# First attention of a four-layer kernel: the row maximum is subtracted by GpSimd before the transposes, and ScalarE exponentiates out of the transposed bank

## The chip, the cores and the metric

The kernel runs on one core of one Trainium2 chip. The metric is device time in microseconds (us), the median of several runs. Lower is better. A core has TensorE (PE, matmuls; its weight loads are listed as PEld), VectorE (DVE), ScalarE (ACT), GpSimd (POOL) and SyncE (SP, which starts the DMAs here). They run side by side and wait for each other on semaphores. Each takes its own instructions in the order of its program.

## The reference

Four layers in a row on an input of 32 x 32 positions with 128 channels: a neighbourhood attention, a routed attention with a 5 x 5 convolution, a banded attention with a mixture of 8 experts, and a full attention with another mixture. The change is in the first layer only. After a group norm it computes

```python
attn = jnp.einsum('bnijd,bniajcd->bnijac', q * scale, k_nb)      # 8 heads of 16, 7 x 7 neighbours
attn = attn + jnp.transpose(bias, (0, 1, 3, 2, 4))[None]
attn = jax.nn.softmax(attn.reshape(b, nh, h, w, k * k), axis=-1)
out = jnp.einsum('bnijac,bniajcd->bnijd', attn, v_nb)
out = out @ proj_w.T + proj_b
```

## The kernel before, in words

The 1024 positions are 8 tiles (t) of 128 tokens, four image rows each. A tile attends to ten image rows, 320 keys; the first and the last tile to seven rows, 224 keys. A table that holds the relative bias, and a huge negative number outside the 7 x 7 window, turns this dense block into the neighbourhood. With 8 heads (h) there are 64 units of work, numbered n = 8t + h and called heads below.

All engines walk through the same steps s = 0, 1, 2, ... with a fixed lag for each kind of work, written out by hand. On PE (`first_attention`, lines 1058 to 1094) step s holds, in this order: the output work of an older tile, the scores of head s (128 tokens by 320 keys, one of four PSUM banks), the transposes of head m = s - 5 (three blocks of 128 keys, into bank 4 or 5 by turns, line 1076), and, when (s - 7) % 4 is 3, the product with the values for four heads (24 matmuls at line 933, the helper `mm`). DVE (lines 1672 to 1695) adds the table to the scores in PSUM, stores the negated sum in SBUF (`arena`) and takes the row minimum into `nmx`, in one instruction of line 1690. ACT (lines 756 to 766) then exponentiates the stored scores in place with `nmx` as bias (line 762, head s - 2). PE transposes these probabilities, and they are copied from PSUM to `pT`: odd heads by ACT (line 727), even heads by DVE (line 1657); `by_act` and `N0_ACT = 2` decide it. A transpose waits until its bank has been copied, and the product with the values waits for the four copies.

The output work of a tile runs behind its heads (`output_steps` on ACT, `output_products` on PE, `normalise` on DVE). With t the tile: ACT copies the product with the values from PSUM (`vsb`, line 738, step 8t + 15); PE transposes it back (line 1047, step 8t + 16); DVE divides by the sum of the probabilities (lines 1665 and 1666, step 8t + 17); PE turns the result (line 1056, step 8t + 18); ACT copies this (`oT`, line 732, step 8t + 19); PE multiplies it with the projection (step 8t + 20); DVE adds it to the residual (line 1677, step 8t + 21). On PE output work comes first in its step. On ACT it comes last in its step (line 766), behind the exponential and the copy of that step.

POOL makes the masked queries of each tile (`split_stacks`, line 537: one instruction of 1024 columns for a tile, two buffers). When all eight are made it goes on to small sums of weights and biases for the second layer (lines 593 to 608), rounds off the low part of the convolution weights (`convw_low`, line 610), waits for the last score reduction, clears the padded image `kvpad` (line 613), and takes the root for the second group norm (line 617).

Of the kernel before, what the change touches and what calls it, by code (L numbers as in the profile page):

```python
# [15 lines left out]
ALU = mybir.AluOpType  # L16
# [14 lines left out]
HEADS = T * NH8  # L31
N0_EXP, N0_T, N0_V = 2, 5, 7
N1_ROW, N1_TURN, N1_EXP, N1_V = 5, 8, 9, 10
# [7 lines left out]
CONV_PASSES = 3 * 25  # L41
N0_ACT = 2
RADIUS = 32
# [14 lines left out]
def by_act(m, every):  # L58

    return (m % every == every - 1) if every > 0 else (m % -every != -every - 1)  # L60


def act_copies(n, every):

    return n // every if every > 0 else n - n // -every

VEC = {}  # L70
for _name, _cols in (("n0_q_b", 4), ("n0_k_b", 4), ("n1_q_b", 4), ("n1_k_b", 4), ("L0_conv_proj_b", 1),
# [40 lines left out]
    "values_copied": [("n0_vc", T), ("n1_vc", T)],  # L112
    "queries_split": [("n0_qm", T), ("n1_qm", T), ("n2_qm", T)],
    "scores_ps": [("n0_s", HEADS), ("n1_s", HEADS), ("n2_s", T * NH4), ("n3_s", T)],
# [3 lines left out]
    "turned_p_ps": [("n0_pt", HEADS), ("n2_pt", T)],  # L118
    "turned_p_act": [("n0_pta", act_copies(HEADS, N0_ACT)), ("n2_pta", T)],
    "turned_p_dve": [("n0_ptd", HEADS - act_copies(HEADS, N0_ACT))],  # L120
    "with_values_ps": [("n0_pv", HEADS // 4), ("n1_pv", HEADS // 4), ("n2_pv", T), ("n3_pv", 2 * T)],
# [32 lines left out]
def build(nc, A, out):  # L154
    with ExitStack() as ctx:
# [211 lines left out]
        def n0_w(t):  # L367
            k0, k1 = n0_keys(t)
            return k1 - k0
# [16 lines left out]

        def copied(eng, name, m, every):

            if by_act(m, every):
                eng.wait_ge(*at(f"{name}_pta", act_copies(m + 1, every)))  # L390
            else:
                eng.wait_ge(*at(f"{name}_ptd", m + 1 - act_copies(m + 1, every)))

        block = ctx.enter_context(nc.Block())
# [32 lines left out]
        def _(pool):  # L427
# [96 lines left out]

            def split_stacks(name):

                for t in range(T):
                    if t == 0:
                        pool.wait_ge(*at(f"{name}_st", 16))
                    if name == "n1" and t == T - 1:  # L530
                        token_root("ln1", 0)
                    if name == "n0" and t >= 2:
                        pool.wait_ge(*at("n0_s", NH8 * (t - 1)))
                    if name == "n1" and t >= Q_COPIES:
                        pool.wait_ge(*at("n1_ts", NH8 * (t - Q_COPIES + 1)))
                    dst, mask = (qr[:, t % 2], mask2) if name == "n0" else (q1[t % Q_COPIES], mask2n)
                    pool.tensor_tensor(dst.rearrange("p (g a) n -> p g a n", a=2),  # L537
                                       qst[:, :, P * t:P * t + P].unsqueeze(2).broadcast_to([P, 4, 2, P]),
                                       mask[:, :].unsqueeze(1).unsqueeze(3).broadcast_to([P, 4, 2, P]),
                                       ALU.mult).then_inc(S(f"{name}_qm"), 1)  # L540
                    pool.wait_ge(*at(f"{name}_qm", t + 1))
                    if name == "n1":
                        if t == 0:
                            pool.wait_ge(*at("kvpad_ready", 2))
                            pool.tensor_tensor(kv_low, kvpad.rearrange("p r w -> p (r w)"), kv_high[:, :].bitcast(F32),
                                               ALU.subtract).then_inc(S("kv_low"), 1)
                            pool.wait_ge(*at("kv_low", 1))
                        if t >= 2:
                            pool.wait_ge(*at("n1_pv", 2 * (t - 1)))
                        if t == 0:  # L550
                            pool.wait_ge(*at("topi_ready", 1))
                            pool.wait_ge(*at("l1_v", 2))
                        for j in range(KV):

                            r = pool.value_load(topi[t:t + 1, j:j + 1], min_val=0, max_val=T - 1)
                            pool.tensor_tensor(vfil[:, t % 2, j:j + 1, :], vaug[:, bass.ds(r, 1), :],  # L556
                                               ones[:, 0:1].unsqueeze(2).broadcast_to([P, 1, VW]),
                                               ALU.mult).then_inc(S("v_gathered"), 1)
                            pool.wait_ge(*at("v_gathered", KV * t + j + 1))

# [30 lines left out]
            link(pool.memset(kv_high[:, :].bitcast(F32), 0.0))  # L591
            split_stacks("n0")
            pool.wait_ge(*at("fold_turned", 2))
# [7 lines left out]
            for a in range(2):  # L601
# [6 lines left out]
            pool.wait_ge(*at("bias_fold", 2))  # L608
            pool.wait_ge(*at("conv_w_high", 1))
            pool.tensor_tensor(convw_low[:, :, :], convw[:, :, :], convw_high[:, :, :].bitcast(F32),  # L610
                               ALU.subtract).then_inc(S("conv_w_low"), 1)
            pool.wait_ge(*at("n0_sr", HEADS))
# [3 lines left out]
            pool.wait_ge(*at("ones_cols", 2))  # L616
            root("g", 1, gv[:, :], grs[:, :], 1)

            split_stacks("n1")
            token_root("ln2", 0)  # L620
# [71 lines left out]
        def _(act):  # L692
# [28 lines left out]

            def evac_pT(name, m, w):

                act.wait_ge(*at(f"{name}_pt", m + 1))
                if m >= 8:
                    act.wait_ge(*at(f"{name}_pv", (m - 8) // 4 + 1))
                act.activation(pT[:, m % 8, 0:w], ps[:, 4 + m % 2, 0:w], ACT.Copy).then_inc(S(f"{name}_pta"), 1)

            def o_copy(name, t, bank, rows=P):
# [201 lines left out]
        def _(pe):  # L931
# [595 lines left out]
        def _(dve):  # L1527
# [123 lines left out]

            def evac_pT(name, m, w):

                dve.wait_ge(*at(f"{name}_pt", m + 1))
                if m >= 8:
                    dve.wait_ge(*at(f"{name}_pv", (m - 8) // 4 + 1))
                dve.tensor_copy(pT[:, m % 8, 0:w], ps[:, 4 + m % 2, 0:w]).then_inc(S(f"{name}_ptd"), 1)

            def normalise(name, t, bank, nh, hd, step=None):
# [12 lines left out]
            for s in range(HEADS + N0_V + 17):  # L1672
# [10 lines left out]
                if s < HEADS:  # L1683
# [4 lines left out]
                    if t >= 3 and h == 0:  # L1688
# [3 lines left out]
                                             ALU.add, ALU.min, nmx[:, t, h:h + 1]).then_inc(S("n0_sr"), 1)  # L1692
                m = s - N0_T
# [418 lines left out]
```

## Time and profile before

| | |
|---|---|
| median of 3 runs | 535.54 us (535.5 to 537.57) |
| span of the profiled execution | 539.7 us |
| PE busy in the span | 482.6 us, 89% |
| DVE busy | 313.4 us, 58% |
| ACT busy | 243.4 us, 45% |
| POOL busy | 132.9 us, 25% |
| first attention, first scores to last projection | 39.7 to 100.4 us |

Busy time is the sum of an engine's instructions. The profiled execution's span is the time from its first to its last instruction; it is longer than the median of the timed runs by 4.2 us. A row of the timeline gives start, length, engine, line, operation, output and inputs, and in brackets how long the engine had stood idle before it and what ended that. A row with xN merges N instructions. Matmul ends are modelled.

### The profile page before, as it was taken

To read this page: it belongs to the slowest core of one execution; us is meant where nothing else is said; L and a number is where in the kernel's file an instruction comes from. 1 tells how busy PE (TensorE), PEld (TensorE's weight loads), DVE (VectorE), ACT (ScalarE), POOL (GpSimd) and SP (SyncE) were. 2 spreads that over 40 slices of the span, in tenths; PEclk is the share of its full clock that TensorE was granted. 3 is DMA by queue.
4 is the path that set the end of the run, shared out by engine and by line. 5 is a ranking of instruction groups with operands and counts; after the bars stand their busy time and mean duration, and the time that the engine had idled before them with its cause. 6 is when DMAs were issued, how large, how long until landed. Compare 5 with 4: busy or idle time off the path is not lost.

```text
span 539.7 us, 9856 instructions
## 1 busy us (share of the span) xinstructions
PE 482.6 (89%) x3723; PEld 360.1 (67%) x3723; DVE 313.4 (58%) x830; ACT 243.4 (45%) x473; POOL 132.9 (25%) x187
## 2 busy tenths in 40 slices
PE   4988999795999999975886899999999999979994
PEld 3276676433677677763575789999998444567983
DVE  3858787478856668828366742233216531367367
ACT  0838877173355555640263495444440223310630
POOL 7622236004413323213331321112003300021000
PEclk9999999799799999997799699999999958979998
DMA  8000000000000000034000001111112000000001
GB/s 292 4 2 2 1 2 1 1 2 1 1 1 2 1 1 2 2 130 182 2 1 2 19 1 41 40 39 40 40 40 58 1 0 0 2 0 0 2 1 39
DMA packets 4680, 13.49 MB, mean 25 GB/s; under 512 B 466, under 2 KB 1562, under 8 KB 4250
## 3 DMA queue, kind: packets, MB, share of 16 engines
q1 hardware_dynamic: 4634, 12.86, 7.0%
q8 instruction: 30, 0.49, 0.4%
q14 instruction: 16, 0.13, 0.1%
HBM read 12.34 MB, written 0.52 MB: 24 GB/s over the span
## 4 chain that ended last, share of the span: by engine, by line
PE 75%; DVE 14%; ACT 4%; issue 3%; POOL 2%; DMA 1%; DVEq 1%; POOLq 0%; ACTq 0%
PE ps L933 68%; PE ps L1076 3%; DVE tabs L1568 2%; PE ps L943 2%; DVE st L1552 1%; PE ps L1056 1%; POOL rstd L463 1%; DVE arena L1690 1%; DMA xT<-in_xT_dram 1%; DVE oK L1666 1%; ACT arena L812 1%; DVE nmx L1830 1%; DVE arena L1827 1%; DVEq L1716 1%; PE ps L1047 1%
## 5 line engine op out<-in xcount | busy, mean ns | idle before, releaser
L933 PE MATMUL ps<-kr,qr 128*128 128x512 f32 (+3 forms) x328 | 92.8, 399 | 6.1 <-DVE kr L1717 2.4
L933 PEld LDWEIGHTS ps<-kr,qr 128*128 128x128 f32 x328 | 61.1, 193 | 22.8 <-issue 6.5
L847 ACT ACTIVATE arena<-ps,first 128x512 f32<-128x512 f32 x64 | 42.6, 689 | 38.5 <-PE ps L933 38.5
L933 PEld LDWEIGHTS ps<-fw,arena 128*128 128x128 f32 x512 | 58.3, 192 | 0.6
L933 PE MATMUL ps<-fw,arena 128*128 128x128 f32 x512 | 58.3, 275 | 0.0
L1786 DVE TENSOR_REDUCE nmx<-ps 128x1 f32<-128x512 f32 x64 | 43.8, 686 | 22.2 <-PE ps L933 21.7
L799 ACT ACTIVATE pT<-ps 128x512 f32<-128x512 f32 x64 | 38.3, 598 | 39.9 <-PE ps L933 39.3
L1905 DVE SCALAR_TENSOR_TENSOR aK<-ps,cw,aK 128x128 f32<-128x128 f32 x64 | 18.0, 344 | 63.4 <-PE ps L933 63.4
L463 POOL TENSOR_TENSOR rstd<-ve,nhalf 128x4 f32<-128x4 f32 x14 | 14.2, 1016 | 102.2 <-DVE ve L1561 102.1
L933 PE MATMUL ps<-kr 128*128 128x512 f32 x76 | 37.4, 582 | 1.0 <-ACT kr L910 1.0
L1690 DVE CUSTOM_DVE_ANT_0 arena<-ps,tabs 128x320 f32<-128x320 f32 (+1 forms) x64 | 28.8, 459 | 14.7 <-PE ps L933 14.7
L933 PE MATMUL ps<-pT,tabs 128*32 128x128 f32 (+2 forms) x576 | 35.6, 295 | 0.7 <-ACT pT L799 0.7
L762 ACT ACTIVATE arena<-arena,nmx 128x320 f32<-128x320 f32 (+1 forms) x64 | 32.2, 534 | 1.9 <-DVE nmx L1690 1.9
L1076 PE MATMUL ps<-ident,arena 128*64 128x128 f32 (+2 forms) x176 | 30.3, 277 | 1.1 <-ACT arena L762 0.5
L933 PE MATMUL ps<-first 128*128 128x256 f32 x98 | 30.2, 464 | 1.1 <-ACT arena L750 0.7
L715 ACT ACTIVATE pT<-ps,lowbias,islow 128x512 fp32r<-128x512 f32 x32 | 24.6, 778 | 12.8 <-PE ps L933 10.9
L556 POOL TENSOR_TENSOR tabs<-vaug,ones 128x151 f32<-128x151 f32 x32 | 14.3, 447 | 64.5 <-PE ps L933 36.7
L933 PEld LDWEIGHTS ps<-kr 128*128 128x128 f32 x76 | 16.3, 221 | 19.3 <-issue 16.3
L933 PEld LDWEIGHTS ps<-first 128*128 128x128 f32 x98 | 22.2, 237 | 4.8 <-ACT arena L750 0.9
L537 POOL TENSOR_TENSOR qr<-fw,mask 128x1024 fp32r<-128x1024 f32 x8 | 15.2, 1895 | 40.6 <-PE ps L933 35.8
L933 PEld LDWEIGHTS ps<-pT,tabs 128*32 128x32 f32 (+2 forms) x576 | 18.3, 111 | 6.6 <-issue 2.0
L933 PE MATMUL ps<-kv_high,convw_high 128*128 128x512 f32 x50 | 22.1, 442 | 0.0
(311 smaller groups left out, 937.2 us busy)
## 6 DMA issues: line engine op xcount, KB each, us to landing
fw<-in_m_w_dram SPq DMA_DIRECT2D x2, 2048.0 KB, 10.3
fw<-in_m_w_dram SPq DMA_DIRECT2D x16, 256.0 KB, 3.0
convw<-in_convw_dram SPq DMA_DIRECT2D x1, 1600.0 KB, 10.5
rows<-in_rows_dram SPq DMA_DIRECT2D x1, 584.0 KB, 6.1
xT<-in_xT_dram SPq DMA_DIRECT2D x1, 512.0 KB, 3.6
out_dram<-aK SPq DMA_DIRECT2D x2, 256.0 KB, 2.3
w<-in_w_dram SPq DMA_DIRECT2D x1, 448.0 KB, 6.9
late<-in_late_dram SPq DMA_DIRECT2D x1, 360.0 KB, 10.9
```

Of the source, the lines that this page charges most:

```text
L463: pool.tensor_tensor(dst, src, nhalf[:, 0:n], ALU.pow).then_inc(S(f"{name}_root"), 1)
L537: pool.tensor_tensor(dst.rearrange("p (g a) n -> p g a n", a=2), qst[:, :, P * t:P * t + P].unsqueeze(2).broadcast_to([P, 4, 2, P]), mask[ ...
L556: pool.tensor_tensor(vfil[:, t % 2, j:j + 1, :], vaug[:, bass.ds(r, 1), :], ones[:, 0:1].unsqueeze(2).broadcast_to([P, 1, VW]), ALU.mult). ...
L715: act.activation(pT[:, u % 4, :].bitcast(F32R), ps[:, u % 4, :], ACT.Identity, bias=lowbias[:, layer, a, k:k + 1], scale=islow[:, low:low ...
L762: act.activation(v, v, ACT.Exp, bias=nmx[:, t, h:h + 1], scale=-1.0).then_inc(S("n0_p"), 1)
L799: act.activation(pT[:, u % 8, :], ps[:, 4 + u % 2, :], ACT.Exp).then_inc(S("n1_p"), 1)
L847: act.activation(hid(e)[:, c // 2, HALF * (c % 2):HALF * (c % 2) + HALF], ps[:, c % 4, :], func, bias=col("L2_ffn_b1", FC * e + c // 2)).t ...
L933: return pe.matmul(dst, lhsT, rhs, start=start, stop=stop, skip_group_check=True)
L1076: ins = pe.transpose(ps[0:n, 4 + m % 2, P * j:P * j + P], arena_s(m // NH8)[:, m % NH8, P * j:P * j + n], ident[:, :])
L1690: dve.tensor_tensor_reduce(arena_s(t)[:, h, 0:w], ps[:, s % 4, 0:w], tab[:, h, :, :].rearrange("p l j -> p (l j)"), -1.0, FMAX, ALU.add, A ...
L1786: dve.tensor_reduce(nmx[:, s // NH8, s % NH8:s % NH8 + 1], ps[:, s % N1_S, :], AX.X, ALU.max, negate=True).then_inc(S("n1_nmx"), 1)
L1905: dve.scalar_tensor_tensor(acc[:, t, :], ps[:, 4 + 2 * (e % 2) + t // 4, P * (t % 4):P * (t % 4) + P], cw[:, t, e:e + 1], acc[:, t, :], AL ...
```

## The change

GpSimd subtracts `nmx` from the stored scores of each head, in place. The transposes then turn these shifted (still negated) scores. ScalarE reads the transposed bank, exponentiates with scale -1 and writes `pT`. So ScalarE runs one instruction for each head where it ran one and a half, VectorE copies nothing into `pT`, and GpSimd gets 64 new instructions. The queries are now masked in two instructions of 512 columns for each tile, placed between the subtractions. `N0_ACT`, `by_act`, `copied` and both `evac_pT` go. The small sums, `convw_low` and `kvpad` on GpSimd come behind the last subtraction, the root ahead of `kvpad`, and `convw_low` last. `split_stacks("n1")` becomes `second_queries()` with the same work.

```diff
+            def first_queries(t):
+                if t >= 2:
+                    pool.wait_ge(*at("n0_s", NH8 * (t - 1)))
+                for a in range(2):
+                    pool.tensor_scalar(qr[:, t % 2].rearrange("p (g a) n -> p g a n", a=2)[:, :, a, :],
+                                       qst[:, :, P * t:P * t + P], mask2[:, a:a + 1], None,
+                                       ALU.mult).then_inc(S("n0_qm"), 1)
+            def first_attention_shifts():
+                pool.wait_ge(*at("n0_st", 16))
+                first_queries(0)
+                first_queries(1)
+                for n in range(HEADS):
+                    t, h = divmod(n, NH8)
+                    if h == 0 and 1 <= t < T - 1:
+                        first_queries(t + 1)
+                    v = arena_s(t)[:, h, 0:n0_w(t)]
+                    pool.wait_ge(*at("n0_sr", n + 1))
+                    pool.tensor_scalar(v, v, nmx[:, t, h:h + 1], None, ALU.subtract).then_inc(S("n0_less"), 1)
...
-            split_stacks("n0")
+            first_attention_shifts()
             pool.wait_ge(*at("fold_turned", 2))
...
-            pool.wait_ge(*at("conv_w_high", 1))
-            pool.tensor_tensor(convw_low[:, :, :], convw[:, :, :], convw_high[:, :, :].bitcast(F32),
-                               ALU.subtract).then_inc(S("conv_w_low"), 1)
+            root("g", 1, gv[:, :], grs[:, :], 1)
             pool.wait_ge(*at("n0_sr", HEADS))
             pool.memset(kvpad[:, :, :], 0.0).then_inc(S("kvpad_zero"), 1)
...
-            root("g", 1, gv[:, :], grs[:, :], 1)
-            split_stacks("n1")
+            pool.wait_ge(*at("conv_w_high", 1))
+            pool.tensor_tensor(convw_low[:, :, :], convw[:, :, :], convw_high[:, :, :].bitcast(F32),
+                               ALU.subtract).then_inc(S("conv_w_low"), 1)
+            second_queries()
...
             for s in range(HEADS + N0_V + 17):
-                n = s - N0_EXP
-                if 0 <= n < HEADS:
-                    t, h = divmod(n, NH8)
-                    act.wait_ge(*at("n0_sr", n + 1))
-                    v = arena_s(t)[:, h, 0:n0_w(t)]
-                    act.activation(v, v, ACT.Exp, bias=nmx[:, t, h:h + 1], scale=-1.0).then_inc(S("n0_p"), 1)
                 m = s - N0_T
-                if 0 <= m < HEADS and by_act(m, N0_ACT):
-                    evac_pT("n0", m, P * len(n0_tiles(m // NH8)))
+                if 0 <= m < HEADS:
+                    w = P * len(n0_tiles(m // NH8))
+                    act.wait_ge(*at("n0_pt", m + 1))
+                    if m >= 8:
+                        act.wait_ge(*at("n0_pv", (m - 8) // 4 + 1))
+                    act.activation(pT[:, m % 8, 0:w], ps[:, 4 + m % 2, 0:w], ACT.Exp, scale=-1.0).then_inc(S("n0_p"), 1)
                 output_steps("n0", s - N0_V)
...
-                            pe.wait_ge(*at("n0_qm", t + 1))
+                            pe.wait_ge(*at("n0_qm", 2 * (t + 1)))
...
-                        pe.wait_ge(*at("n0_p", m + 1))
+                        pe.wait_ge(*at("n0_less", m + 1))
                         if m >= 2:
-                            copied(pe, "n0", m - 2, N0_ACT)
+                            pe.wait_ge(*at("n0_p", m - 1))
...
-                        for i in range(4):
-                            copied(pe, "n0", m - 3 + i, N0_ACT)
+                        pe.wait_ge(*at("n0_p", m + 1))
...
-                if 0 <= m < HEADS and not by_act(m, N0_ACT):
-                    evac_pT("n0", m, P * len(n0_tiles(m // NH8)))
```

## Rows read from the trace of the kernel before

**Rows 1.** The page: its head, and busy time by engine.
```profile
span 539.7 us, 9856 instructions
PE 482.6 (89%) x3723; PEld 360.1 (67%) x3723; DVE 313.4 (58%) x830; ACT 243.4 (45%) x473; POOL 132.9 (25%) x187
```

**Rows 2.** Windows: stretch, its length, busy time (instructions) by engine, TensorE clock, DMA.
```profile
57.00:64.50 7.50, 7.26 (x87) 5.31 (x85) 6.00 (x24) 5.93 (x14) 1.91 (x2) 1.00 0.01 2
...
284.00:288.00 4.00, 3.04 (x26) 2.69 (x25) 2.00 (x10) 2.67 (x9) 0.00 (x0) 1.00 0.02 4
...
300.00:304.00 4.00, 3.83 (x17) 3.43 (x18) 2.31 (x6) 2.25 (x3) 0.90 (x1) 0.50 0.22 64
```

**Rows 3.** Waits, 42 to 97 us: who waited for whom, sum, times, longest.
```profile
PEld ps L1056 <- DVE oK L1666: 3.1, 7, 0.5
```

**Rows 4.** Timeline of one tile period: start, length, engine, line, operation.
```profile
56.52 0.49 PE L1076 MATMUL ps<-ident,arena 128*128 128x128 f32 x3
...
57.05 0.49 ACT L727 ACTIVATE pT<-ps 128x384 f32<-128x384 f32 x1 [0.56 <-PE ps L1076]
...
57.43 1.00 ACT L762 ACTIVATE arena<-arena,nmx 128x320 f32<-128x320 f32 x2
...
59.52 0.27 ACT L732 ACTIVATE oT<-ps 128x128 f32<-128x128 f32 x1
...
59.76 0.49 PE L1076 MATMUL ps<-ident,arena 128*128 128x128 f32 x3
...
59.98 0.30 PEld L933 LDWEIGHTS ps<-oT,first 128*128 128x128 f32 x2
...
63.13 0.38 ACT L738 ACTIVATE vsb<-ps 128x256 f32<-128x256 f32 x1
63.25 0.49 PE L1076 MATMUL ps<-ident,arena 128*128 128x128 f32 x3
...
63.57 0.20 PEld L1047 LDWEIGHTS ps<-ident,vsb 128*128 128x128 f32 x2
```

**Rows 5.** Timeline, end of the first attention: from ACT's two output copies to PE.
```profile
97.51 0.38 ACT L738 ACTIVATE vsb<-ps 128x256 f32<-128x256 f32 x1 [0.85 <-PE ps L933]
97.94 0.20 PEld L1047 LDWEIGHTS ps<-ident,vsb 128*128 128x128 f32 x2 [0.76 <-ACT vsb L738]
...
99.38 0.28 ACT L732 ACTIVATE oT<-ps 128x128 f32<-128x128 f32 x1 [1.48 <-PE ps L1056]
99.70 0.40 PEld L933 LDWEIGHTS ps<-oT,first 128*128 128x128 f32 x2 [0.56 <-ACT oT L732]
```

**Rows 6.** ACT's groups by form: busy us, mean ns; exponential and copy out of PSUM.
```profile
L799 ACT ACTIVATE pT<-ps 128x512 f32<-128x512 f32 x64 | 38.3, 598 | 39.9 <-PE ps L933 39.3
...
L885 ACT ACTIVATE pT<-ps 128x512 f32<-128x512 f32 x16 | 9.6, 597 | 17.5 <-PE ps L933 17.4
```

**Rows 7.** POOL's groups by form: busy us, mean ns of one, idle before.
```profile
L484 POOL TENSOR_SCALAR qr<-fw 128x512 fp32r<-128x512 f32 x8 | 4.9, 621 | 57.4 <-PE ps L933 57.4
L649 POOL TENSOR_SCALAR bT<-nT,first 128x1024 f32<-128x1024 f32 x4 | 4.8, 1200 | 3.1 <-ACT nT L698 3.1
...
L565 POOL TENSOR_TENSOR aK<-aK,rows 128x512 f32<-128x512 f32 x2 | 2.6, 1278 | 3.5 <-DVE tabs L1568 3.5
...
L613 POOL MEMSET tabs<- 128x1296 f32 x1 | 1.2, 1187 | 3.7 <-DVE nmx L1690 3.7
...
L602 POOL TENSOR_SCALAR lowbias<-b_fold,islow 128x4 f32<-128x4 f32 x2 | 0.5, 270 | 0.2
```

**Rows 8.** Timeline, start of the first attention: ACT's first exponentials, first transposes of three blocks.
```profile
40.67 1.98 ACT L762 ACTIVATE arena<-arena,nmx 128x224 f32<-128x224 f32 x5 [1.93 <-DVE nmx L1690]
...
46.43 0.52 PE L1076 MATMUL ps<-ident,arena 128*128 128x128 f32 x3 [0.29 <-DVE pT L1657]
```

**Rows 9.** Timeline behind the first attention: the convolution's low weights, root, norm, second queries.
```profile
82.74 7.05 POOL L610 TENSOR_TENSOR convw_low<-convw,convw_high 128x3200 fp32r<-128x3200 f32 x1
...
104.36 0.57 POOL L463 TENSOR_TENSOR grs<-gv,nhalf 128x1 f32<-128x1 f32 x1 [9.54 <-DVE gv L1545]
104.97 1.00 DVE L1548 TENSOR_SCALAR nT<-xT,gm,grs 128x512 f32<-128x512 f32 x2 [0.75 <-POOL grs L463]
...
124.92 1.89 POOL L537 TENSOR_TENSOR qr<-fw,mask2n 128x1024 fp32r<-128x1024 f32 x1 [19.99 <-DVE fw L1623]
```

**Rows 10.** Timeline at 304 us: a POOL instruction beside a DVE instruction with two SBUF inputs.
```profile
304.29 2.23 POOL L649 TENSOR_SCALAR cT<-nT,first 128x1024 f32<-128x1024 f32 x1
304.33 1.28 DVE L1885 TENSOR_TENSOR kr<-bT,kr 128x1024 fp32r<-128x1024 f32 x1 [2.02 <-POOL bT L649]
```

More of the change, by code:

```diff
@@ L31 @@
 HEADS = T * NH8
-N0_EXP, N0_T, N0_V = 2, 5, 7
+N0_T, N0_V = 5, 7
 N1_ROW, N1_TURN, N1_EXP, N1_V = 5, 8, 9, 10
@@ L41 @@
 CONV_PASSES = 3 * 25
-N0_ACT = 2
 RADIUS = 32
@@ L55 @@
 COMBINE = [(i, k) for part in range(2) for i in range(2) for k in range(SC // 2 * part, SC // 2 * (part + 1))]
[L58 to L65, printed above, removed]
 VEC = {}
@@ L112 @@
     "values_copied": [("n0_vc", T), ("n1_vc", T)],
-    "queries_split": [("n0_qm", T), ("n1_qm", T), ("n2_qm", T)],
+    "queries_split": [("n0_qm", 2 * T), ("n1_qm", T), ("n2_qm", T)],
     "scores_ps": [("n0_s", HEADS), ("n1_s", HEADS), ("n2_s", T * NH4), ("n3_s", T)],
@@ L118 @@
     "turned_p_ps": [("n0_pt", HEADS), ("n2_pt", T)],
-    "turned_p_act": [("n0_pta", act_copies(HEADS, N0_ACT)), ("n2_pta", T)],
-    "turned_p_dve": [("n0_ptd", HEADS - act_copies(HEADS, N0_ACT))],
+    "turned_p_act": [("n2_pta", T)],
+    "less_maximum": [("n0_less", HEADS)],
     "with_values_ps": [("n0_pv", HEADS // 4), ("n1_pv", HEADS // 4), ("n2_pv", T), ("n3_pv", 2 * T)],
@@ L385, in hid @@
             return arena[:, 4096 * (e % 2):4096 * (e % 2) + 4096].rearrange("p (c n) -> p c n", c=FC)
[L387 to L392, printed above, removed]
         block = ctx.enter_context(nc.Block())
@@ L523, in small_consts @@
                 pool.wait_ge(*at("w3_sums", 1))
-            def split_stacks(name):
+            def first_queries(t):
[5 more added lines that the diff above has]
+                                       ALU.mult).then_inc(S("n0_qm"), 1)
@@ L527, in split_stacks, with second_queries @@
+            def second_queries():
                 for t in range(T):
                     if t == 0:
-                        pool.wait_ge(*at(f"{name}_st", 16))
-                    if name == "n1" and t == T - 1:
+                        pool.wait_ge(*at("n1_st", 16))
+                    if t == T - 1:
                         token_root("ln1", 0)
-                    if name == "n0" and t >= 2:
-                        pool.wait_ge(*at("n0_s", NH8 * (t - 1)))
-                    if name == "n1" and t >= Q_COPIES:
+                    if t >= Q_COPIES:
@@ L535, in split_stacks @@
                         pool.wait_ge(*at("n1_ts", NH8 * (t - Q_COPIES + 1)))
-                    dst, mask = (qr[:, t % 2], mask2) if name == "n0" else (q1[t % Q_COPIES], mask2n)
-                    pool.tensor_tensor(dst.rearrange("p (g a) n -> p g a n", a=2),
+                    pool.tensor_tensor(q1[t % Q_COPIES].rearrange("p (g a) n -> p g a n", a=2),
                                        qst[:, :, P * t:P * t + P].unsqueeze(2).broadcast_to([P, 4, 2, P]),
-                                       mask[:, :].unsqueeze(1).unsqueeze(3).broadcast_to([P, 4, 2, P]),
-                                       ALU.mult).then_inc(S(f"{name}_qm"), 1)
@@ L541, in split_stacks @@
[L541 to L559, printed above, removed]
@@ new lines, in second_queries @@
+                                       mask2n[:, :].unsqueeze(1).unsqueeze(3).broadcast_to([P, 4, 2, P]),
+                                       ALU.mult).then_inc(S("n1_qm"), 1)
+                    pool.wait_ge(*at("n1_qm", t + 1))
+                    if t == 0:
+                        pool.wait_ge(*at("kvpad_ready", 2))
+                        pool.tensor_tensor(kv_low, kvpad.rearrange("p r w -> p (r w)"), kv_high[:, :].bitcast(F32),
+                                           ALU.subtract).then_inc(S("kv_low"), 1)
+                        pool.wait_ge(*at("kv_low", 1))
@@ new lines, in second_queries @@
+                    if t >= 2:
+                        pool.wait_ge(*at("n1_pv", 2 * (t - 1)))
+                    if t == 0:
+                        pool.wait_ge(*at("topi_ready", 1))
+                        pool.wait_ge(*at("l1_v", 2))
+                    for j in range(KV):
+                        r = pool.value_load(topi[t:t + 1, j:j + 1], min_val=0, max_val=T - 1)
+                        pool.tensor_tensor(vfil[:, t % 2, j:j + 1, :], vaug[:, bass.ds(r, 1), :],
+                                           ones[:, 0:1].unsqueeze(2).broadcast_to([P, 1, VW]),
+                                           ALU.mult).then_inc(S("v_gathered"), 1)
+                        pool.wait_ge(*at("v_gathered", KV * t + j + 1))
@@ L720, in _ @@
             stack_highs("n0", 0)
[L722 to L727, printed above, removed]
             def o_copy(name, t, bank, rows=P):
@@ L1650, in _ @@
             evac_values("n0_v_ps", "n0_v", (0, 1, 2), vaug_heads, row("L0_conv_v_b"), (0, 1, 2))
[L1652 to L1657, printed above, removed]
             def normalise(name, t, bank, nh, hd, step=None):
@@ L1692, in _ @@
                                              ALU.add, ALU.min, nmx[:, t, h:h + 1]).then_inc(S("n0_sr"), 1)
-                m = s - N0_T
-                if 0 <= m < HEADS and not by_act(m, N0_ACT):
-                    evac_pT("n0", m, P * len(n0_tiles(m // NH8)))
             dve.wait_ge(*at("n0_add", T))
```

## The prediction, made before the changed kernel had run

> **What bounds the kernel now.** I read the page first: PE is busy 89% of the span, no other engine over 58% [rows 1]. Then the windows, cut at the period of a tile. From 49 to 87 us the first attention repeats itself every 7.5 us, eight heads each. In such a window PE is busy 7.26 of 7.50 us at full clock, DVE 6.00, ACT 5.93, POOL 1.91 [rows 2]. So PE sets the pace here, and neither of the two engines from which work is taken does. What PE loses is seen in the waits: it stands 3.1 us in 7 places, 0.44 us each, in front of line 1056, for DVE's division [rows 3]. Last I read the timeline of one tile, for the order in which ACT and PE meet [rows 4]. There the reader should look at the two output copies of ACT, `oT` at 59.52 and `vsb` at 63.13. Each starts before the transposes of its own step (59.76 and 63.25), and PE goes straight on to what needs it: 0.22 us later to the projection, 0.32 us later to the transposes of line 1047.
>
> **What ScalarE's part costs.** An exponential out of PSUM takes 598 ns for 512 columns where a copy takes 597 [rows 6], so one of 384 columns costs what the copy of 384 does, 0.49 us [rows 4]. ACT gets lighter: 8 x 0.49 for the heads of a tile and 0.65 for the outputs, 4.6 us against 5.93. But its order changes. Before, in step 8t+15 the head to be copied is m = 8t+10 and in step 8t+19 it is 8t+14. Both are even, so DVE copied them, and ACT had only an exponential of an already reduced head in front of its output copy. Now ACT exponentiates every head out of the bank, ahead of the output copy of the same step. This wait for the transposes of that very step is new; queued behind it is the output copy, and PE waits for that with the first instruction of its next step. PE and ACT take turns where they overlapped.
>
> The price, from the start of a step's transposes: 0.53 us until ACT can read the bank (56.52 to 57.05), 0.38 until ACT's next instruction starts behind one of 0.49 (57.05 to 57.43) [rows 4]; then the output copy and its way to PE. For `vsb` that is 0.43 (97.51 to 97.94), for `oT` 0.32 (99.38 to 99.70) [rows 5].
> - `vsb`: 0.53 + 0.38 + 0.43 = 1.34 us from transposes to line 1047, before 0.32 (63.25 to 63.57) [rows 4]: +1.02.
> - `oT`: 0.53 + 0.38 + 0.32 = 1.23 us to the projection, before 0.22 (59.76 to 59.98) [rows 4]: +1.01.
>
> Nothing else fills these gaps, since PE takes its instructions in order. Each happens 7 times: for tile 7 the steps 71 and 75 have no head left. In each seven I price one, at the narrow last tile with two blocks, at 0.8, and for `vsb` also the first. Sum: 5 x 1.02 + 2 x 0.8 + 6 x 1.01 + 0.8 = 13.6 us. As PE then issues its load and matmul together after standing, up to 0.1 may come back each time; I take 0.04, 0.5 in all: **+13.1 us**, with ends 12.2 and 14.5.
>
> **What VectorE's part gives.** DVE loses 4 copies for each tile. DVE has slack in each period; what its lateness costs PE is at most the 0.44 us at line 1056 [rows 3]. The division stands behind the score reduction of the head before, and that still waits for its scores; the division's own length stays too. So only the bit by which a copy delayed that reduction is won. Between 0 and 0.44 I take 0.1: **-0.7 us**, ends 0 and -3.1. The round trip of a transposed bank stays: ACT copied the odd heads before and takes as long now.
>
> **What GpSimd's part costs.** No row has a subtraction of 320 columns. Between 270 ns for 4 columns and 1200 for 1024 (both with pointer operands) [rows 7] a line gives 0.56 us for 320 and 0.47 for 224; between 270 and the 621 of 512 columns 0.49 and 0.42. Far above lies a two-input sum, 1278 for 512 [rows 7], in proportion 0.80 and 0.56. A tile's queries are two of 512 columns, 0.62 to 0.73 each. I take the upper line: 8 x 0.56 + 1.46 = 5.9 us for each tile, under the old period and under my new one of 9.4 us; at 0.80, and 1.28 for each query instruction, 9.0, still under. A head's transposes come five steps after its scores, so a tile's queries (1.46 us) ahead of its first subtraction are covered. The start is tighter: the first maximum is there at 40.67; 8 x 0.47 + 1.46 + 0.56 puts head 8 at 46.45, and its transposes started at 46.43 [rows 8]: **0 us**; ends -0.6 (with the lower line), and +2.1 with the two-input price.
>
> The trace has POOL's instruction of 1024 columns at 2.23 us beside a DVE instruction with two SBUF inputs, 1.20 alone [rows 10, 7]. In the first attention no DVE instruction has two SBUF inputs (its scores, products and sums come from PSUM), so I add nothing. The Trainium skill, "SBUF — State Buffer", section Who interferes with whom, states the reason: DVE and GpSimd share a pair of ports, which one instruction holds to its end, when DVE has two SBUF inputs or is in a two-port mode. By that rule, the trace agrees.
>
> **What is moved on GpSimd.** Behind the last subtraction come ten or so small sums like those of line 602 (270 ns [rows 7]). POOL stood idle for 9.54 us ahead of the root [rows 9], which hides them. `convw_low`, 7.05 us, now follows `kvpad` and ends some 8.4 us after the root; the second queries begin 20 us after it [rows 9]. That idle time hides it; without it the 7 us would be on the path. `kvpad`'s clearing (1187 ns [rows 7]) now starts when the root ends, at the moment when DVE starts its two scalings of line 1548 (104.97) [rows 9], on which the whole second layer waits. If they get in each other's way it costs up to 1.2 us; if not, nothing. I take nothing: DVE is 0.02 to 0.1 us ahead by these rows.
>
> **The sum.** 13.1 - 0.7 + 0 = **+12.4 us**. In the profiled execution: 539.7 + 12.4 = 552.1 us of span. The median of the runs shown lies 4.2 us below that execution, so the time is 535.5 + 12.4 = **547.9 us**.
>
> **The rivals.**
> - *The clearing holds up the norm* (1.2 us, at the root). For it: the pair of rows 10, a blocked instruction. Against: it only writes, and starts second. It gives 549.1 us. Chance 0.2. The skill's rule (same page and section) would block whichever comes second, if DVE's scaling runs in a two-port mode.
> - *GpSimd or the clock is worse than I think.* With the two-input price the start loses 2.1 us: 550.0. With PE idle about a quarter of the stage, its clock might fall: it is 0.50 from 300 to 304 us [rows 2], which would double a period's 7.3 us of PE work and swallow its 2 us of waits, some 5 us more for each; two such periods give 558. Against: from 284 to 288 PE is busy 3.04 of 4 us, three quarters, and has its full 1.00 [rows 2]. Chance 0.08.
> - *Only one of the two output copies holds PE.* Then some 7 us less: 541. It needs a slack that I overlook behind `oT` or `vsb`. Chance 0.04.
> - *Faster: the wait at line 1056 is what decides.* If the new waits of ACT don't reach PE, the change leaves only DVE's relief, and the whole 3.1 us of rows 3 may go: 532.4 us. It decides if ACT's exponential ends before PE has finished the step's transposes, which the 0.53 us of rows 4 speaks against (PE's own part of a step is shorter). Chance 0.03.
> - *It does not do what it says*: if ACT still copied half of the heads, nothing would change by much. The diff leaves no such path: 535.5 us, chance 0.02.
>
> **Numbers.** My forecast has 0.63. Its own ends: 535.5 + 12.2 - 3.1 - 0.6 = 544.0 below, and 535.5 + 14.5 + 1.2 = 551.2 above with the clearing; the two-input price partly overlaps this. I go from 543.4 to 552, 0.6 to 0.8 further, for the scatter of a median. That leaves out the one-copy, faster and unchanged cases and the clock's, 0.17 at most. A measurement of this kernel tells about 0.5% (2.7 us) from no change. Faster by more 0.03, within 0.02, slower 0.95.
>
> **What will show it.** The period of a tile goes from 7.5 to about 9.4 us. ACT's `vsb` and `oT` copies start about 0.4 us after the exponential of their step, not ahead of its transposes. PE waits about 0.8 to 1.0 us for `vsb` at line 1047 and as much for `oT` ahead of the projection, 7 times each. PE's busy share of the stage falls to about 75% with the clock at 1.00. POOL's subtraction takes 0.49 to 0.56 us and nobody waits for it past the start. I am wrong if the period stays near 7.5, if PE waits mostly for GpSimd, or if the stretch after 104 us grows.

## The result: 7.5% slower, 3.4 times the loss that was forecast

The changed kernel takes 578.69 us (median of 4 runs, 576.61 to 580.15), the kernel before 536.56 beside it (4 runs, 535.5 to 537.89): ratio 1.0752 [1.0711, 1.0794], 42 us more. Forecast were 547.9 us and a range up to 552. The sign was right, the size and the reason were not. Some executions of a kernel run over 1.5% above its fastest, at a lower mean granted clock; every ratio here is taken without them.

Page of the changed kernel: head, busy time by engine, and three of its costliest groups (busy us, mean ns, idle before).
```profile
span 576.7 us, 9831 instructions
...
PE 504.1 (87%) x3723; PEld 372.4 (65%) x3723; DVE 303.4 (53%) x798; ACT 231.2 (40%) x441; POOL 207.4 (36%) x259
...
L525 POOL TENSOR_SCALAR arena<-arena,nmx 128x320 f32<-128x320 f32 (+1 forms) x64 | 64.6, 1056 | 5.5 <-DVE nmx L1671 5.4
...
L510 POOL TENSOR_SCALAR qr<-fw,mask 128x512 fp32r<-128x512 f32 x16 | 25.1, 1591 | 5.9 <-DVE fw L1611 5.9
```
Against [rows 1], DVE and ACT lost about as much as the diff takes from them (10 and 12 us). POOL gained 74.5 us: its two lines alone are busy for 89.7. One query instruction takes 1591 ns, where I had 730. The 1056 ns of the subtraction mix two widths.

Groups of the changed kernel by form: the subtraction of 320 columns.
```profile
L525 POOL TENSOR_SCALAR arena<-arena,nmx 128x320 f32<-128x320 f32 x48 | 51.3, 1121 | 0.0
```
A subtraction of 320 columns takes 1121 ns, where I had 0.56 us by my line. The records of neighbours overlap a little, so the 48 together are busy for 51.3 us, 1.07 each. The idle time ahead of them is 0.0: all 48 follow without a gap. That is the sign of an engine that sets the pace. The chain of the work that ended last says the same (start, length, engine, tile, line, count):
```profile
51.53 8.50 POOL arena L525 x8
60.02 3.09 POOL qr L510 x2
63.11 8.50 POOL arena L525 x8
71.61 3.09 POOL qr L510 x2
```
Eight subtractions and two query instructions, 8.50 + 3.09 = 11.59 us, tile after tile up to 98 us; before, a tile took 7.5 us [rows 2].

Windows of the changed kernel (columns as in [rows 2]): two in the first attention, one behind it, where the clock falls.
```profile
46.00:60.00 14.00, 11.00 (x67) 7.90 (x67) 4.78 (x20) 4.09 (x10) 14.00 (x14) 0.50 0.00 0
...
71.50:83.00 11.50, 8.34 (x73) 5.69 (x69) 4.04 (x18) 3.93 (x10) 11.50 (x11) 0.85 0.01 1
...
322.00:326.00 4.00, 3.98 (x20) 3.69 (x19) 1.22 (x6) 1.01 (x3) 0.49 (x1) 0.50 0.02 4
```
POOL is busy 14.00 of 14.00 us and 11.50 of 11.50. The busy digits of PE mislead here: from 46 to 60 us it shows 11.00 of 14, but for 67 matmuls at a granted clock of 0.50 (1.2 GHz); at full clock 87 took 7.26 us [rows 2]. PE, which waits for POOL, was also granted half its clock in this stretch. POOL's work per tile took 11.6 us in the period from 51.53 us, at a mean granted clock of 0.55, and again in the one from 63.11, at 1.00, so while POOL paces the lower clock costs nothing.

Timeline of the changed kernel, one step and the next tile's first transposes:
```profile
67.25 0.49 PE L1065 MATMUL ps<-ident,arena 128*128 128x128 f32 x3
...
67.78 0.49 ACT L754 ACTIVATE pT<-ps 128x384 f32<-128x384 f32 x1 [1.11 <-PE ps L1065]
...
68.17 0.38 ACT L729 ACTIVATE vsb<-ps 128x256 f32<-128x256 f32 x1
...
68.59 0.20 PEld L1036 LDWEIGHTS ps<-ident,vsb 128*128 128x128 f32 x2 [1.12 <-ACT vsb L729]
...
75.82 0.45 PEld L1065 LDWEIGHTS ps<-ident,arena 128*128 128x128 f32 x3 [1.55 <-POOL arena L525]
```
Waits of the changed kernel, 38 to 150 us (sum, times, longest):
```profile
PEld ps L1065 <- POOL arena L525: 11.0, 15, 2.5
...
PEld ps L1036 <- ACT vsb L729: 8.9, 8, 1.3
...
PEld ps L922 <- ACT oT L723: 7.6, 8, 1.0
```
So the order that I priced is there to the digit: the exponential starts 0.53 us after the transposes, the copy 0.39 later, PE 0.42 after that, 1.34 in all. But up to 98 us it is not what ends last: what PE loses there it would otherwise lose in front of POOL. Behind 98 us the chain runs through PE and through ACT's output copies too.

The stage from the first row reduction (40.23 us before, 41.34 after) to the root went from 64.1 to 95.7 us. Its end (start, length, engine, line; in brackets the wait):
```profile
137.06 0.59 POOL L443 TENSOR_TENSOR grs<-gv,nhalf 128x1 f32<-128x1 f32 x1 [9.89 <-DVE gv L1533]
137.68 1.93 DVE L1536 TENSOR_SCALAR nT<-xT,gm,grs 128x512 f32<-128x512 f32 x2 [0.77 <-POOL grs L443]
137.70 1.18 POOL L609 MEMSET tabs<- 128x1296 f32 x1
...
139.65 1.22 DVE L1679 TENSOR_REDUCE n_mean<-nT 128x8 f32<-128x1024 f32 x1
```
DVE's pair of scalings takes 1.93 us instead of 1.00 [rows 9]: the clearing that moved behind the root starts 0.02 us after it and holds up the first of the two, which takes 1.49 us.

**Where 37.0 us of span went** (539.7 to 576.7): 1.1 ahead of the stage, 31.6 in it, 0.9 in the scalings, 3.4 in the layers behind. The 1.1 did not come again: in the repeat of experiment 4 the stage starts at 40.3 us. The 3.4 goes with the clock: it is 0.50 from 322 us on, where the matching work before still had 1.00, and all of it has arisen by 340 us (from the root to the first instruction of line 647, line 649 before, 203.0 us against 198.7, which holds the 0.9 of the scalings too). A span is some 2 us shorter than the time of its execution (576.7 for 578.42 us), so the profiled execution of before took about 541.7 us, 5 above the median of 536.56: that is the rest up to 42.

### The profile page after: what moved, and what is told of

It is laid out like the page before. It is cut to its first block, busy times and chain, and to the rows that moved or that the text cites. A ratio compares the mean times of both kernels' runs of the same rounds, so it can differ in the third digit from the quotient of the medians.

```text
span 576.7 us, 9831 instructions
## 1 busy us (share of the span) xinstructions
PE 504.1 (87%) x3723; PEld 372.4 (65%) x3723; DVE 303.4 (53%) x798; ACT 231.2 (40%) x441; POOL 207.4 (36%) x259
## 4 chain that ended last, share of the span: by engine, by line
PE 69%; POOL 12%; DVE 11%; ACT 3%; issue 3%; DMA 1%; DVEq 0%; POOLq 0%
PE ps L922 64%; POOL arena L525 7%; POOL qr L510 3%; DVE tabs L1556 2%; PE ps L932 2%; PE ps L1065 1%; DVE st L1540 1%; PE ps L1036 1%; POOL rstd L443 1%; DMA xT<-in_xT_dram 1%; ACT arena L801 1%; DVE nmx L1808 1%; DVE arena L1805 1%; DVE nmx L1764 1%; PE ps L1045 0%
## 5 line engine op out<-in xcount | busy, mean ns | idle before, releaser
L922 PE MATMUL ps<-kr,qr 128*128 128x512 f32 (+3 forms) x328 | 97.2, 413 | 5.2 <-DVE kr L1695 2.3
L922 PEld LDWEIGHTS ps<-kr,qr 128*128 128x128 f32 x328 | 63.7, 201 | 23.5 <-issue 8.3
L525 POOL TENSOR_SCALAR arena<-arena,nmx 128x320 f32<-128x320 f32 (+1 forms) x64 | 64.6, 1056 | 5.5 <-DVE nmx L1671 5.4
L788 ACT ACTIVATE pT<-ps 128x512 f32<-128x512 f32 x64 | 38.3, 598 | 40.2 <-PE ps L922 39.6
L754 ACT ACTIVATE pT<-ps 128x384 f32<-128x384 f32 (+1 forms) x64 | 29.4, 464 | 56.7 <-PE ps L1065 56.7
L1065 PE MATMUL ps<-ident,arena 128*64 128x128 f32 (+2 forms) x176 | 36.1, 318 | 7.9 <-POOL arena L525 7.6
L1065 PEld LDWEIGHTS ps<-ident,arena 128*64 128x64 f32 (+2 forms) x176 | 22.1, 148 | 12.1 <-POOL arena L525 11.0
L510 POOL TENSOR_SCALAR qr<-fw,mask 128x512 fp32r<-128x512 f32 x16 | 25.1, 1591 | 5.9 <-DVE fw L1611 5.9
```

What stands on the lines that cost most here:

```text
L510: pool.tensor_scalar(qr[:, t % 2].rearrange("p (g a) n -> p g a n", a=2)[:, :, a, :], qst[:, :, P * t:P * t + P], mask2[:, a:a + 1], None, ...
L525: pool.tensor_scalar(v, v, nmx[:, t, h:h + 1], None, ALU.subtract).then_inc(S("n0_less"), 1)
L788: act.activation(pT[:, u % 8, :], ps[:, 4 + u % 2, :], ACT.Exp).then_inc(S("n1_p"), 1)
L922: return pe.matmul(dst, lhsT, rhs, start=start, stop=stop, skip_group_check=True)
L1065: ins = pe.transpose(ps[0:n, 4 + m % 2, P * j:P * j + P], arena_s(m // NH8)[:, m % NH8, P * j:P * j + n], ident[:, :])
```

## The experiments

None of these kernels leaves out part of the computation. Ratios are to the kernel before, on the same chip.

**1. What one GpSimd instruction costs, by its form.** The kernel before, with ten forms of instruction behind its last GpSimd work, when all else is over, each on 128 rows, in two rounds:
```diff
+            v, c = pr[:, 0:320], ones[:, 0:1]
+                link(pool.tensor_scalar(v, v, c, None, ALU.subtract))
+                link(pool.tensor_scalar(v, v, c, None, ALU.mult))
+                link(pool.tensor_scalar(v, v, 1.5, None, ALU.mult))
+                link(pool.tensor_scalar(v, v, c, 0.0, ALU.mult, ALU.add))
+                link(pool.tensor_scalar(v, v, -1.0, c, ALU.mult, ALU.add))
+                link(pool.tensor_scalar(v, v, c, 0.0, ALU.subtract, ALU.add))
+                link(pool.tensor_scalar(v, v, c, 1.0, ALU.subtract, ALU.mult))
+                link(pool.tensor_tensor(v, v, c.broadcast_to([P, 320]), ALU.subtract))
+                link(pool.tensor_scalar(pr_r[:, :], pr[:, :], c, None, ALU.mult))
+                link(pool.tensor_scalar(pr_r[:, :], pr[:, :], c, 0.0, ALU.mult, ALU.add))
```


> The kernel before, and behind its last addition, with the chip otherwise idle, ten forms of a GpSimd instruction twice over on scratch data (the output is not touched). Theory F (the form sets the price: tensor_scalar with one operation is slow, with multiply and add it is fast): 320 columns, subtract or multiply alone, 1.1 us, with a pointer or an immediate alike; multiply then add 0.5 to 0.56 us; 512 columns rounded to fp32r 1.6 us alone, 0.62 to 0.73 us as multiply then add. Rival C (the forms cost the same and the 1.12 us of the changed kernel come from other engines' traffic, or from writing in place): every form of 320 columns 0.5 to 0.6 us here. A third outcome: two operations other than multiply and add are slow too.

Timeline of its POOL, in the order of the diff (the second round agrees within 0.01 us):
```profile
535.68 1.09 POOL L694 TENSOR_SCALAR pT<-pT,ones 128x320 f32<-128x320 f32 x1
...
536.87 1.10 POOL L695 TENSOR_SCALAR pT<-pT,ones 128x320 f32<-128x320 f32 x1
...
538.06 1.01 POOL L696 TENSOR_SCALAR pT<-pT 128x320 f32<-128x320 f32 x1
...
539.16 0.53 POOL L697 TENSOR_SCALAR pT<-pT,ones 128x320 f32<-128x320 f32 x1
...
539.80 0.53 POOL L698 TENSOR_SCALAR pT<-pT,ones 128x320 f32<-128x320 f32 x1
...
540.43 1.37 POOL L699 TENSOR_SCALAR pT<-pT,ones 128x320 f32<-128x320 f32 x1
...
541.89 1.36 POOL L700 TENSOR_SCALAR pT<-pT,ones 128x320 f32<-128x320 f32 x1
...
543.34 0.72 POOL L701 TENSOR_TENSOR pT<-pT,ones 128x320 f32<-128x320 f32 x1
...
544.15 1.57 POOL L702 TENSOR_SCALAR qr<-pT,ones 128x512 fp32r<-128x512 f32 x1
...
545.82 0.69 POOL L703 TENSOR_SCALAR qr<-pT,ones 128x512 fp32r<-128x512 f32 x1
```
The tile names are those of the memory that the buffers share. The multiply-then-add costs 0.53 us for 320 columns, between my two lines (0.49 and 0.56); the same multiply without an add costs 1.10. It is neither the subtraction (the multiply alone is as slow) nor the pointer (a constant: 1.01), nor having one operation, since the pairs subtract-add and subtract-multiply cost 1.37. Of the `tensor_scalar` forms tried only multiply-then-add is fast; the two-input subtraction, 0.72, comes next. And no other engine runs beside these: contention with DVE is not needed for the high price. Why the forms differ so, no run here shows.

The Trainium skill, "GPSIMD Engine Reference", section 3.1 Elementwise — side-by-side cycle accounting, gives about 1.8 cycles at 1.2 GHz for an element as the best case of a tight loop, by which 320 columns would be an estimated 0.48 us. The multiply-then-add is near that; the form in this change takes more than twice as long.

**2. The cheap forms in the changed kernel.** The subtraction v - nmx, whose result the exponential took with a scale of -1, becomes -v + nmx, and the scale goes; the queries' product gets a sum with zero.
```diff
-                                       qst[:, :, P * t:P * t + P], mask2[:, a:a + 1], None,
-                                       ALU.mult).then_inc(S("n0_qm"), 1)
+                                       qst[:, :, P * t:P * t + P], mask2[:, a:a + 1], 0.0,
+                                       ALU.mult, ALU.add).then_inc(S("n0_qm"), 1)
...
-                    pool.tensor_scalar(v, v, nmx[:, t, h:h + 1], None, ALU.subtract).then_inc(S("n0_less"), 1)
+                    pool.tensor_scalar(v, v, -1.0, nmx[:, t, h:h + 1], ALU.mult, ALU.add).then_inc(S("n0_less"), 1)
...
-                    act.activation(pT[:, m % 8, 0:w], ps[:, 4 + m % 2, 0:w], ACT.Exp, scale=-1.0).then_inc(S("n0_p"), 1)
+                    act.activation(pT[:, m % 8, 0:w], ps[:, 4 + m % 2, 0:w], ACT.Exp).then_inc(S("n0_p"), 1)
```


> The changed kernel with both kinds of GpSimd instruction written as multiply then add: the shift as -1 times the score plus nmx (ScalarE then exponentiates with scale 1), the query mask as multiply then add 0. If GpSimd's price is what the prediction missed and the rest of its sum holds: 549 us (535.5 + 12.4, and 0.9 for the clearing that collides with line 1548), a tile period of 9.4 us, PE waiting for the two output copies of ACT about 0.8 to 1.0 us each, 7 times. If GpSimd's price was not the cause: 575 to 579 us as the changed kernel. If ACT's order costs nothing: 533 to 537 us.

Measured: 551.49 us, ratio 1.0199 [1.0116, 1.0282]. From the first reduction to the root 40.2 to 117.3, 77.1 us: 13.0 more than before. Its groups by form, the root, then a window of one period, then a part of the timeline:
```profile
L525 POOL TENSOR_SCALAR arena<-arena,nmx 128x320 f32<-128x320 f32 x48 | 25.3, 534 | 18.7 <-DVE nmx L1671 17.6
...
L510 POOL TENSOR_SCALAR qr<-fw,mask 128x512 fp32r<-128x512 f32 x16 | 10.9, 691 | 4.8 <-DVE fw L1611 4.8
```
```profile
117.30 0.57 POOL L443 TENSOR_TENSOR grs<-gv,nhalf 128x1 f32<-128x1 f32 x1 [10.12 <-DVE gv L1533]
```
```profile
60.02:69.42 9.40, 7.52 (x86) 5.33 (x85) 4.41 (x20) 4.36 (x11) 5.58 (x12) 1.00 0.01 2
```
```profile
62.24 0.49 PE L1065 MATMUL ps<-ident,arena 128*128 128x128 f32 x3
...
63.16 0.27 ACT L723 ACTIVATE oT<-ps 128x128 f32<-128x128 f32 x1
63.48 0.30 PEld L922 LDWEIGHTS ps<-oT,first 128*128 128x128 f32 x2 [1.01 <-ACT oT L723]
...
66.75 0.49 PE L1065 MATMUL ps<-ident,arena 128*128 128x128 f32 x3
...
68.09 0.20 PEld L1036 LDWEIGHTS ps<-ident,vsb 128*128 128x128 f32 x2 [1.12 <-ACT vsb L729]
```
With POOL's price as I had it, the kernel does what I predicted: a period of 9.4 us, POOL 5.58 of it (forecast 5.9), 1.24 us from the transposes to the projection (1.23) and 1.34 to the `vsb` transposes (1.34). The two mechanisms don't add: POOL's price alone makes the period 11.6 (experiment 3), ACT's order alone 9.4, both 11.6.

**3. The order of ScalarE, undone alone and with the cheap forms.** The output copy goes ahead of the step's exponential:
```diff
             for s in range(HEADS + N0_V + 17):
+                output_steps("n0", s - N0_V)
                 m = s - N0_T
...
-                output_steps("n0", s - N0_V)
```


> The changed kernel with nothing but ACT's output copies ahead of the exponential in their step; GpSimd's instructions stay slow. Theory (GpSimd's 11.6 us for each tile bound the stage and hide ACT's order): 576 to 579 us, within 2 us of the changed kernel, period 11.6 us. Rival (the two costs add, each on the path): 13 us less, 565 us.

> As two_op, and ACT's output copies stand ahead of the exponential in their step. Theory (ACT's order is worth 13 us once GpSimd is fast): 535 to 537 us, a period of 7.4 to 7.5 us. Rival (the output copies hold nobody, the remaining loss is GpSimd's latency or the clock): as two_op, within 1 us.

Order alone: 569.97 us, 1.0539 [1.0421, 1.0656], the stage 92.3 us. POOL in its timeline:
```profile
64.07 8.52 POOL L525 TENSOR_SCALAR arena<-arena,nmx 128x320 f32<-128x320 f32 x8
72.55 3.12 POOL L510 TENSOR_SCALAR qr<-fw,mask 128x512 fp32r<-128x512 f32 x2
...
134.70 0.59 POOL L443 TENSOR_TENSOR grs<-gv,nhalf 128x1 f32<-128x1 f32 x1 [7.17 <-DVE gv L1533]
```
The period stays at 11.6 us. Of the 3.4 us gained in the stage, 2.7 come from the tail behind POOL's last subtraction (its wait for the root falls from 9.89 to 7.17), and 0.7 from ahead of it. The total fell further than the 576 to 579 us expected, as the profiled execution is also 5.8 us shorter behind the root (433.8 against 439.6); by experiment 4 that part differs by 8 us between two executions of one kernel. Together with the cheap forms: 538.2 us, 0.9949 [0.9911, 0.9986], stage 62.7 us, one period:
```profile
60.09:67.45 7.36, 7.09 (x86) 5.32 (x85) 4.40 (x20) 4.47 (x10) 5.54 (x12) 1.00 0.01 2
```
and of PE's waits, 45 to 95 us, only this one of any size is left:
```profile
PEld ps L1045 <- DVE oK L1647: 2.9, 6, 0.5
```
It answers to [rows 3] (3.1 us in 7). The two edits together take off all of the 31.6 us in the stage and 1.4 more. With cheap GpSimd forms, ScalarE's order alone is thus worth 77.1 - 62.7 = 14.4 us of the stage. For the 1.4 under the kernel before, VectorE's relief is the only one of my terms left, and I had 0.7 for it; but this kernel also takes its output copies ahead of the exponential, which the kernel before does not, and no run tried either alone.

**4. The changed kernel again, and each cheap form alone,** on one other chip. The rival here was that part of the loss belongs to the one execution.

> The changed kernel as it is, on the chip of the next three kernels. By its first measurement 7.5% over the kernel before. Theory (of the 37 us between the two profiled spans about 3 are TensorE's clock in a later stage, which falls at another time in each execution): the later part, from the second norm's root to the end, differs by some us from run to run, while root minus first subtraction stays at 95.2 us. Rival (the loss behind the root belongs to the change): the later part is 439.6 us again.

> The changed kernel with only the shift as multiply then add (0.53 us); the two query masks of a tile stay at 1.57 us each. Theory: GpSimd's sum for a tile is 8 x 0.53 + 3.13 = 7.4 us, under ACT's period of 9.4, so ACT's order sets the period, 9.4 us, and only the start is later than in the kernel with both by about 1.5 us: 1.02 to 1.03 of the kernel before. Rival (3.1 us of masks in one piece ahead of a tile's first subtraction hold the transposes each time): period near 10.5 us.

> The changed kernel with only the query masks as multiply then add (0.69 us for 512 columns instead of 1.57); the shift stays one subtraction of 1.1 us. Theory (GpSimd's sum sets the period as long as it is over ACT's 9.4 us): period 8 x 1.07 + 1.36 = 9.9 us, root 1.7 us a tile earlier, some 10 to 12 us less than the changed kernel. Rival (what counts is the latency of a single subtraction): the period stays near 11.6 us.

The changed kernel again: 1.0672 [1.062, 1.0724], stage 95.6 us. The stage's loss repeats to 0.1 us, that behind the stage does not: from root to end 431.4 us instead of 439.6 (before: 435.3), and in the window that matches the one at 322 us the clock holds:
```profile
319.00:323.00 4.00, 3.40 (x29) 3.02 (x29) 2.12 (x11) 1.15 (x3) 0.58 (x1) 1.00 0.02 4
```
Only the queries in the cheap form (the first part of the diff of 2): 1.0372 [1.0347, 1.0398], stage 83.6 us, and a period of 8.50 + 1.3 that POOL still fills:
```profile
59.48:69.30 9.82, 7.91 (x89) 5.45 (x87) 4.71 (x20) 4.35 (x10) 9.82 (x11) 1.00 0.00 1
```
Only the subtraction and the exponential (the rest of it): 1.0346 [1.0316, 1.0375], stage 78.1 us. POOL's sum falls to some 7.4 us and is hidden, as ACT's order gives 9.40 between these two:
```profile
70.75 3.10 POOL L510 TENSOR_SCALAR qr<-fw,mask 128x512 fp32r<-128x512 f32 x2
...
80.15 3.10 POOL L510 TENSOR_SCALAR qr<-fw,mask 128x512 fp32r<-128x512 f32 x2
```
The two cheap forms take off 12.1 and 17.6 us of the stage alone and 18.6 together, as below 9.4 us nothing more is gained in a period. Periods of 11.6, 9.8, 9.4 and 9.4 us for POOL sums of 11.6, 9.8, 7.4 and 5.6: the longer of POOL's sum and 9.4, four times over. In all, this last kernel is slower than that of 2 by more than its stage (1.0 us) explains. From root to end the profiled executions of these kernels take 431 to 440 us, and the changed kernel alone spans 8 us of that; I put the difference there, and no run here settles it.

**5. The clearing.** Both kernels start from the one of 3 with both edits. In one the root goes behind the clearing:
```diff
-            root("g", 1, gv[:, :], grs[:, :], 1)
...
             pool.wait_ge(*at("ones_cols", 2))
+            root("g", 1, gv[:, :], grs[:, :], 1)
             pool.wait_ge(*at("conv_w_high", 1))
```


> Both forms as multiply then add, ACT's output copies first in their step, and GpSimd clears the padded image ahead of the root as the kernel before does. Theory (the clearing and VectorE's scaling of line 1536 share an SBUF port, so one of the two scalings takes 1.48 us instead of 0.54): both scalings 0.54 us, 0.9 us less than two_op_order between root and n_mean; in all 1 to 2 us under the kernel before, ratio 0.995 to 1.0. Rival (the longer scaling comes from something else): 1.48 us again.

Measured: 1.0072 [1.0046, 1.0097]. Its timeline:
```profile
102.75 0.58 POOL L443 TENSOR_TENSOR grs<-gv,nhalf 128x1 f32<-128x1 f32 x1 [6.30 <-DVE gv L1533]
103.36 7.70 DVE L1536 TENSOR_SCALAR nT<-xT,gm,grs 128x512 f32<-128x512 f32 x2 [0.76 <-POOL grs L443]
103.40 6.92 POOL L614 TENSOR_TENSOR convw_low<-convw,convw_high 128x3200 fp32r<-128x3200 f32 x1
```
Now `convw_low` is next behind the root, and DVE's first scaling, though its record starts 0.04 us earlier, waits out all of its 6.92 us: it takes 7.24 of the pair's 7.70. So the 0.995 to 1.0 expected was missed: with the clearing out of the way the collision moved to the longer instruction behind it. In the other kernel the clearing waits for the two scalings instead:
```diff
-            pool.wait_ge(*at("n0_sr", HEADS))
+            pool.wait_ge(*at("g1_norm", 2))
             pool.memset(kvpad[:, :, :], 0.0).then_inc(S("kvpad_zero"), 1)
```
Beside it, on the same chip, the one of 3 with both edits was run again.

> two_op_order (both GpSimd forms as multiply then add, output copies first in ACT's step), and behind the root GpSimd waits for VectorE's two scalings of line 1536 before it clears the padded image and rounds off convw_low. Theory (GpSimd and a VectorE scaling lock each other out): both scalings 0.54 us and 1.00 us together, n_mean 1.6 us after the root's start as in the kernel before, where two_op_order has 2.6 and kvpad_early 8.4; convw_low ends about 10 us ahead of the second queries. In all 1 to 2 us under the kernel before: ratio 0.994 to 0.999. Rival (the wait pushes convw_low or the clearing onto the path): second queries later than 22 us after the root.

> two_op_order again, beside guarded on one chip: 0.9 us over it between root and n_mean. Stage from first reduction to root 62.5 us (before 64.1), n_mean 2.6 us after the root. Ratio to the kernel before 0.995 to 1.0.

Timeline of the guarded kernel:
```profile
104.87 1.00 DVE L1536 TENSOR_SCALAR nT<-xT,gm,grs 128x512 f32<-128x512 f32 x2 [0.76 <-POOL grs L443]
105.91 1.22 DVE L1679 TENSOR_REDUCE n_mean<-nT 128x8 f32<-128x1024 f32 x1
105.99 1.18 POOL L609 MEMSET tabs<- 128x1296 f32 x1 [1.16 <-DVE nT L1536]
```
The pair is back at 1.00 us, and the reduction `n_mean` starts 1.65 us after the root, against 2.6 without the guard: the collision's price is 0.95 us. In the total it can't be told: 0.9991 [0.9946, 1.0036] guarded (7 of 12 runs count), 0.9987 [0.9956, 1.0019] not (10 of 12). So this is no version that beats the kernel before for sure: the stage is 1.1 to 1.4 us shorter, one comparison gave 0.9949 and the next 0.9987.

## Why the prediction was wrong, step by step

- **What bounds the kernel before: PE, in the first attention.** Held; undoing both costs brings back a period of 7.36 us with PE busy 7.09.
- **ScalarE's part, +13.1 us.** Right in mechanism, a little small in size: in the changed kernel it is hidden up to 98 us, but with cheap GpSimd forms it is worth 14.4 us of stage (77.1 to 62.7), just inside my end of 14.5. With the 1.4 of the next point that makes 13.0, where all my terms made 12.4. The waits are listed 8 times each; the eighth is that of tile 7 at the end, which the kernel before has too [rows 5], so the 7 new ones held. One reading under it was wrong: [rows 6] shows two exponentials, lines 799 and 885, and no copy. The price of 0.49 us held all the same, for the exponential of 384 columns measures 0.49.
- **VectorE's part, -0.7.** Small, as said: at most 1.4 and, in the repeat, 1.1 us, of which the new order may have a part (experiment 3).
- **GpSimd's part. This is the step that failed**: "8 x 0.56 + 1.46 = 5.9 us for each tile, under the old period and under my new one of 9.4 us". It measured 8.50 + 3.09 = 11.6. I drew a line by the number of columns through rows of one opcode [rows 7] without asking which operations stood in it: all its TENSOR_SCALAR rows are multiply-then-add in the code (as `ALU.mult, ALU.add` at line 649), and neither instruction of the change is. My bound from above, 9.0 us from the two-input sum, was no bound either; a form with more work came out as cheaper than one with less. At 11.6 the engine sets the pace, and the "0 us" becomes 31.6 for the stage, ACT's 13 inside it, not beside it.
- **The queries** were part of that slip. I costed the `qr` instructions of the new code from multiply-then-add rows; the change gives them one operation. Mending that alone takes 12.1 us off the stage (95.7 to 83.6).
- **The root.** The clearing's collision, a rival with 0.2, came in both profiles of the changed kernel and cost 0.9 us. "It only writes" and "starts second" were no protection: "DVE is 0.02 to 0.1 us ahead" held by the records (0.02 and 0.04 us), and yet it was DVE that stood. A lead of that size in start times doesn't tell who gets the ports. The Trainium skill, "SBUF — State Buffer", section Who interferes with whom, has the one fully block the other for a whole instruction when DVE's runs in a two-port mode, and lets the pair go to whoever issues first. On the block the trace agrees (7.24 us beside 6.92); on the order it differs, as far as starts in a trace show the issue: the one that started first was blocked. [Rows 10] had shown a case of this too: GpSimd starts 0.04 us ahead of DVE there, and it is GpSimd that takes 2.23 us instead of 1.20.
- **The rivals.** "GpSimd or the clock is worse" named the right engine, with 0.08 and at most 558 us: it looked for the loss at the start and in the clock. The sum per tile against the period was worked out only up to 9.0, a breath under 9.4; that distance should have been a case of its own.
- **What would show it wrong.** The period did not stay near 7.5 us, but nor was it 9.4. "If PE waits mostly for GpSimd" came only in part: that is the largest single wait, 11.0 us, yet the two waits for ACT add up to 16.5. A period of 11.6 us without a gap on GpSimd is the clearer sign, and the list of signs lacked it.

## What to carry to other kernels

Price an instruction that moves to another engine by a row with the same operations and operands, not only the same opcode and size; if none exists, the sum must be tried at twice the price, and where that passes the period, the case belongs in the range. When several engines each gain work, compute every engine's sum for a period and take the longest: the smaller losses disappear in it and come back as soon as it is mended. On GpSimd the instruction with fewer operations can be the dearer one: here a multiply took half the time once zero was added (1.10 and 0.53 us).

## What the runs showed of the hardware

- GpSimd, 320 columns in fp32: multiply-then-add 0.53 us, a subtraction as a two-input instruction with a broadcast column 0.72, one operation 1.01 to 1.10, subtract-then-add or subtract-then-multiply 1.36 to 1.37. At 512 columns, rounded to fp32r, multiply-then-add 0.69 against 1.57 for the multiply alone.
- A DVE scaling of 512 columns (fp32, two pointer operands, one SBUF input) is blocked by a GpSimd instruction, even by one that only writes: 1.93 us for a pair beside the clearing, 7.70 beside the sum of 3200 columns, 1.00 alone.
- The same block stands in the kernel before, at 125.8 us. Its timeline shows a pair of casts at 4.34 us beside two long GpSimd instructions, that of line 537 up to 126.81 [rows 9] and the one below. The first cast takes 1.28 us and the second 3.15; the median of that line's 16 is 0.43.
```profile
125.82 4.34 DVE L1717 CAST kr<-arena 128x512 fp32r x2 [1.04 <-issue]
...
126.90 2.99 POOL L545 TENSOR_TENSOR tabs_parts<-tabs,kv_high 128x1296 fp32r<-128x1296 f32 x1
```
- The clock granted to a PE that waits for POOL differed between two executions of the changed kernel: 0.50 from 46 to 60 us in the one; 1.00 from 46 to 50 and 0.55 from 54 to 60 in its repeat. A tile took 11.6 us in both. The mean of one period was 0.70 with the order undone, and 1.00 in the periods of 9.82, 9.40 and 7.36 us shown here.
